# Step-size stage: seven norms on GpSimd, and eight squares of weights moved into attention pairs

### What is the reference?

```python
x = x + xattn(layernorm(x), ctx, ctx, 0, mask)      # 64 sequences of 64 tokens, 512 channels
x = x + ssm(layernorm(x), in_proj_w, conv_weight, ...)
x = x + ffn(layernorm(x), router_weight, router_bias, expert_bias)

# ssm, where the change acts
proj = einsum('bld,pd->blp', hidden_states, in_proj_w)     # hidden_states is layernorm(x)
dt = proj[..., -H:]                                        # H = 64 heads
dt_p = softplus(dt + dt_bias)
dA = exp(dt_p * -exp(A_log))
# a gated convolution, a scan over the tokens with dA and dt_p, a norm,
# and the output projection follow, for G = 8 groups of channels
```

### What was edited?

The norms of tiles 1 to 7 in stage B go from VectorE to GpSimd, where each is issued right behind its inverse root, before the other work of the turn. VectorE keeps the norm of tile 0. The squares of group 1 go from the eight turns of stage B to attention pairs 20 to 27, with their loads; the pairs 28 and 29, which ran in a loop, are written out. GpSimd's turns of stage B are written out too.

```diff
@@ a_turns
-            with engine.Fori(SPLITS + 4, PAIRS // 2 - 1) as r:
+            with engine.Fori(SPLITS + 4, SPLITS + 8) as r:
                 for par in range(2):
-                    turn(2 * r + par, r, par)
+                    turn(2 * r + par, r, par, again=(r - SPLITS - 4) * 2 + par, tile=r - SPLITS - 4)
+            for i in range(2 * SPLITS + 16, PAIRS - 2):
+                turn(i, i // 2, i % 2)
@@ stage B
-        def b_dve_norm(dve, u, first=False):
-            slot = acc_slot(u)
-            dve.wait_ge(b_rs.sem, b_rs.at(u, 1))
-            if not first:
-                dve.wait_ge(b_t.sem, b_t.at(u - 1, 4))
+        def b_dve_norm(dve):
+            slot = acc_slot(0)
+            dve.wait_ge(b_rs.sem, b_rs.at(0, 1))
             for q in range(4):
                 dve.tensor_scalar(b_xh[:, q, :], acc[:, slot * 4 + q, :], b_mv[:, q, 0:1], b_rstd[:, q:q + 1],
                                   ALU.subtract, ALU.mult).then_inc(b_xn.sem, 1)
+        def b_pool_norm(pool, u):
+            slot = acc_slot(u)
+            pool.wait_ge(b_rs.sem, b_rs.at(u, 1))
+            pool.wait_ge(b_t.sem, b_t.at(u - 1, 4))
+            pool.sem_inc(stand, 1)
+            for q in range(4):
+                pool.tensor_scalar(b_xh[:, q, :], acc[:, slot * 4 + q, :], b_mv[:, q, 0:1], b_rstd[:, q:q + 1],
+                                   ALU.subtract, ALU.mult).then_inc(b_xn.sem, 1)
@@ sync
                     load_x(sp, 2 * r + par + 2)
                     load_ctx(sp, 2 * r + par, par)
+                    load_square(sp, TILES + (r - SPLITS - 5) * 2 + par + 1)
...
                 store_da(sp, u, first)
-                load_square(sp, TILES + 1 + u)
@@ gpsimd
             pool_taps(pool, 0)
-
-            def b_turn(u, r, par, first=False, last=False):
+            b_pool_norm(pool, 1)
+
+            def b_turn(u, last=False):
                 if last:
                     pool.wait_ge(b_dt.sem, b_dt.at(u, 1))
                     pool.memset(w_o.bitcast(F32), 0.0).then_inc(c_init.sem, 1)
-                b_pool_zero(pool, u)
                 if not (last or late_turn(u)):
                     b_pool_rstd(pool, u + 2)
-
-            b_turns(pool, b_turn)
+                    b_pool_norm(pool, u + 2)
+                b_pool_zero(pool, u)
+
+            for u in range(TILES):
+                b_turn(u, last=u == TILES - 1)
@@ scalar, turn of attention
                 act_copy_probs(act, i, 0, 1, first)
                 if square is not None:
                     act_square(act, square, square, tile, 0)
+                if again is not None:
+                    act_square(act, TILES + again, again, tile, 1)
@@ scalar, turn of stage B
                 b_act_da(act, u, first)
-                act_square(act, TILES + u, u, r - par, 1)
@@ vector, turn of stage B
-                if not last:
-                    b_dve_norm(dve, u + 1)
                 b_dve_dt(dve, u, first)
```

More of the change, by code:

```diff
@@ L1514, in _, with turn @@
             pool_subtract(pool, 0, 0)
-            def turn(i, r, par, first=False, late=False, last=False, square=None, split=None, tile=None, total=False):
+            def turn(i, r, par, first=False, late=False, last=False, square=None, split=None, again=None, tile=None, total=False):
                 if not late:
@@ L1678, in _ @@
             a_turns(dve, turn)
-            b_dve_norm(dve, 0, first=True)
+            b_dve_norm(dve)
             b_dve_stats(dve, 1)
```

### Where does the old version spend its time?

How to read it: one execution, slowest core, us unless ns; L and a number is a source line. 1 busy time by engine, 2 the same in 40 slices (tenths; PEclk the granted TensorE clock), 3 DMA queues, 4 the chain that set the end, 5 groups by cost and what they waited for, 6 DMA issues and landing times. The chain is left out here.

```text
span 3352.8 us, 79869 instructions
## 1 busy us (share of the span) xinstructions
PE 3202.8 (96%) x27988; PEld 1738.4 (52%) x27988; DVE 2744.2 (82%) x4063; ACT 1928.7 (58%) x2938; POOL 918.5 (27%) x683
## 2 busy tenths in 40 slices
PE   7878878999999999999999999999999999999997
PEld 5656644555555555555555555555555555555553
DVE  8998997888888888888888888888888888888877
ACT  7898885555555555555555555555555555555556
POOL 7788822111111111111111211121112111111114
PEclk9999989999999999999999999999999999999998
DMA  2222143223323232234222423342223323332202
GB/s 81 61 79 70 46 156 99 82 81 90 119 83 83 89 120 83 83 89 120 83 83 83 127 83 83 83 127 83 83 83 114 95 80 80 114 95 83 70 28 101
DMA packets 141143, 299.51 MB, mean 89 GB/s; under 512 B 15008, under 2 KB 60704, under 8 KB 131872
## 3 DMA queue, kind: packets, MB, share of 16 engines
q1 hardware_dynamic: 138912, 290.44, 29.5%
q0 software_dynamic: 2176, 8.39, 0.8%
HBM read 247.93 MB, written 50.86 MB: 89 GB/s over the span
## 5 line engine op out<-in xcount | busy, mean ns | idle before, releaser
L786 PE MATMUL bank<-work 128*128 128x512 f16 x7680 | 1712.7, 379 | 0.0
L786 PEld LDWEIGHTS bank<-work 128*128 128x128 f16 x7680 | 736.5, 98 | 860.0 <-issue 1.6
L1051 DVE SCALAR_TENSOR_TENSOR work<-bank,cw,work 128x488 f32<-128x488 f32 (+2 forms) x1152 | 840.9, 730 | 201.6 <-ACT work L934 136.4
L834 PE MATMUL bank<-work 128*128 128x512 f16 x3120 | 706.2, 379 | 0.0
L939 ACT ACTIVATE work<-work 128x512 f32<-128x512 f32 x384 | 241.5, 629 | 723.9 <-DVE work L1051 723.4
L272 POOL TENSOR_TENSOR work<-work 128x896 f16<-128x896 f32 x72 | 162.5, 2258 | 1757.4 <-ACT work L267 1757.4
L934 ACT ACTIVATE work<-bank,cb,cw 128x512 f32<-128x512 f32 x384 | 297.3, 774 | 559.5 <-PE bank L786 559.5
L834 PEld LDWEIGHTS bank<-work 128*128 128x128 f16 x3120 | 305.6, 98 | 326.0 <-issue 1.6
L1064 DVE TENSOR_TENSOR_SCAN work<-work,eye 128x512 f32<-128x512 f32 x256 | 410.1, 1623 | 0.0
L1034 DVE SCALAR_TENSOR_TENSOR acc<-bank,work,acc 128x512 f32 (+1 forms) x260 | 194.2, 747 | 208.6 <-PE bank L834 208.3
L405 POOL TENSOR_TENSOR work<-work,small 128x1024 f32<-128x1024 f32 x128 | 242.6, 1897 | 58.1 <-DVE small L394 57.8
(11 more groups left out here) (150 smaller groups left out, 3363.9 us busy)
## 6 DMA issues: line engine op xcount, KB each, us to landing
work<-in_w_all SPq DMA_DIRECT2D x154, 448.0 KB, 4.5
work<-xt SPq DMA_DIRECT2D x64, 1024.0 KB, 4.8
work<-da SPq DMA_DIRECT2D x128, 512.0 KB, 6.9
w_split<-work SPq DMA_DIRECT2D x72, 320.0 KB, 7.1
work<-w_split SPq DMA_DIRECT2D x24, 512.0 KB, 4.3
wo_split<-work SPq DMA_DIRECT2D x72, 128.0 KB, 7.4
acc<-in_x SPq DMA_DIRECT2D x32, 256.0 KB, 3.1
work<-w_split SPq DMA_DIRECT2D x8, 1024.0 KB, 5.9
```

The lines of the kernel that those rows point to most:

```text
L786: mm = pe.matmul(b[:, :], w_g[:, w_part, n, k, :], xT[:, par, x_part, k, :], start=s == 0, stop=s == len(steps) - 1)
L834: mm = pe.matmul(bank[6 + q % 2][:, :], yn[:, y_part, t, q * P:(q + 1) * P], w_o[:, w_part, t, :], start=s == 0, stop=s == len(steps) - 1)
L1051: dve.scalar_tensor_tensor(out=o[:, :, s:], in0=h[:, :, 0:SEQ - s], scalar=cw[:, bass.ds(i, 1), tap], in1=o[:, :, s:], op0=ALU.mult, op1=A ...
```

### What were the times without the change?

| what | value |
|---|---|
| median of 3 runs | 3357.9 us (3356.06 to 3358.88) |
| profiled execution, its own time | 3354.55 us |
| its span in the profile | 3352.8 us |
| busy over the span: TensorE, VectorE, ScalarE, GpSimd | 96%, 82%, 58%, 27% |
| attention, pairs with squares (49.2 to 150.2 us): busy VectorE, ScalarE, GpSimd | 96.02, 96.59, 82.52 us of 101 |
| attention, pairs without (306 to 407 us): busy VectorE, ScalarE, GpSimd | 95.14, 85.96, 81.92 us of 101 |
| stage B (432 to 512 us): busy TensorE, VectorE, ScalarE, GpSimd | 57.55, 69.36, 63.15, 11.13 us of 80 |
| stage B: granted TensorE clock | 0.87 of full speed |

### What was expected?

VectorE was taken to hold the step-size stage, then the TensorE-ScalarE loop at 7.5 us a turn. Gains 10 + 1 + 4.5 less 1 for squares make 14.5 us: 3344 us, 8 in 10 between 3338 and 3352.

### Did it help?

The kernel now needs 0.59% more time.

The changed kernel takes 3376.45 us (median of 5 runs, 3375.18 to 3376.55) against 3356.06 us (5 runs, 3355.52 to 3358.88). The ratio is 1.0059, with a 95% interval of 1.0047 to 1.0071: slower by some 20 us, where 3344 us had been forecast.

A forecast was written before the change was run, and what follows sets the result against it.

The forecast's parts named there:

- The squares: Attention stage: eight pairs that carry the squares cost 1 us, 2.5 at most.
- the price: Step-size stage, GpSimd: four norms of a tile take 3.8 us, by the 1897 ns for 1024 elements.
- A second term of the same loop: Step-size stage: the transposes of the tile before, which gate GpSimd's norm, take 2.0 us.
- just this loop: Step-size stage: GpSimd's norm waits for the tile before's transposes (2.0 us); with 3.8 us for four norms, it fits.
- The way to the other side: At 1.9 us a norm piece, GpSimd's loop takes about 10 us a turn, kernel 3361 us; chance of slower 0.05.
- the sum's 7.5 us a turn: Step-size stage: the loop through TensorE and ScalarE, 7.0 us plus half a microsecond of handing over, sets the turn.
- a gain of 10 us in six turns: Step-size stage: each of six turns gets 1.6 us shorter, 10 us together.
- the first turn: Step-size stage: the first turn gains about 1 us.
- The end of the stage: End of the step-size stage: with squares done earlier, about 4.5 us of TensorE's 5.10 us idling go.
- The prediction's two rounds: Attention stage: two rounds of the same step, 12.6 against 12.4 us apart, taken to show that squares cost little.
- The later stages: Stages after the step-size stage: held by TensorE, they should only start earlier.

### Why was the prediction wrong?

The main cause is the norm on GpSimd. With the squares moved and the norms left on VectorE the kernel took 3351.6 us; with the norms on GpSimd as well, 3376.45. Two steps of the prediction failed there.

The first step that failed is the price. The prediction took four norms of 128x512 elements, the four pieces of a tile, as 3.8 us, half of GpSimd's subtraction of 128x1024 (1897 ns) for each. They took 8.2 to 8.6 us, 2.07 us each. The half would have been right for the operation that it was taken from: a subtraction of two tensors of 128x512 took 1.04 us. The norm is another operation, with one tensor and two scalars of the partition, and that form cost twice as much on GpSimd. A second term of the same loop was low too: the transposes that the next norm waits for were taken as 2.0 us, one reading of the kernel before, where they took 1.97 to 3.68 us by the tile; they took 3.0 to 3.7 us, 3.5 on average. The prediction had checked just this loop, the transposes of a tile and then the norm of the next into the same buffer, and found that it fits. With the measured sizes it comes to some 12 us, and the trace shows it: of the six norms that follow GpSimd's first, five were released by these transposes.

The way to the other side was named with the right mechanism and almost the right price, 1.9 us a piece, but held for unlikely (0.05 for slower). Its 10 us a turn were short of the 12.3 us that the six turns from the transposes of tile 1 to those of tile 7 took on average (450.58 to 524.11 us), and its 3361 us were short by 15.

The Trainium skill, in GPSIMD Engine Reference, section 4.1 (Engine selection), puts GpSimd at about half of VectorE's speed for two inputs and calls one-input work roughly line-rate. The part on one input does not hold here: the one-input norm took 2.07 us a piece on GpSimd and 0.48 us on VectorE (1.91 us for four), and on GpSimd the two-input subtraction was the cheaper one, 1.04 us. The measurement decides. No run has the same two-input operation on both engines; the nearest rows, 1.90 us for 1024 elements a partition on GpSimd and 2.29 us for 2048 on VectorE (a product of two tensors, stage C), are a factor of 1.7 apart.

The second step that failed is a loop that the prediction did not look at. A norm is also released by statistics that stand behind the softplus addition in VectorE's order, and that addition needs the transposes, the copies, the step-size product and the softplus of the tile whose norm was two earlier. In the trace this takes 16 us beside the norm's 8.6, in 24.6 us for two turns, so it is as long as the first loop, and taking away one of the two alone brings little. A second buffer, which takes away the loop that the prediction had looked at, shortened the turn only from 12.3 to 11.7 us. The kernel stayed at 3376.4 us, as the part behind the stage took 6.7 us longer in that run, for a cause that was not separated. With half of each norm left out, so that it takes 4.1 us, nearly the forecast 3.8, the turn was still 9.6 us and the kernel took 3355.8 us, like the kernel before (ratio 0.9997, 0.9987 to 1.0007): even near the price that was forecast, the change would have gained nothing over the kernel before. When VectorE then took the statistics ahead of the softplus addition, the kernel with half norms reached 8.1 us a turn and 3348.5 us. With the whole norm and two buffers the same reordering brought 3376.4 us down to 3370.7, at 11.0 us a turn; with the whole norm and one buffer it was not run.

So the sum's 7.5 us a turn, a gain of 10 us in six turns, became 12.3 us a turn and a loss of 18 us, and the first turn, forecast 1 us shorter, got 4 us longer. VectorE did shed the norm, and VectorE was the engine that set the pace before, but the work landed on a slower engine inside loops that no engine's busy time shows. TensorE, idling up to 7 us for a norm, was granted a lower clock (0.79 of full speed in the stage, 0.86 before), and its transposes took 3.5 us on average against 2.8; the runs do not tell how much of the loss this is by itself, since it comes with the waiting.

The other terms held. The end of the stage gave 4 us in TensorE's idling for the sum of squares (5.10 to 1.14 us), forecast 4.5. The squares cost nothing that shows in attention: the eight pairs took 102.7 us with them and 103.1 without, forecast 1 us. The prediction's two rounds, 12.6 us apart with squares and 12.4 without, were single readings: over eight rounds of each stretch of the kernel before it is 12.5 with and 12.7 without. The later stages, held by TensorE, only started later: 0.3 us of difference. What holds the turn at 8.1 us in the best order, and not at 7.5, was not separated.

### What carries over to other kernels?

A price for a new engine has to come from the same operation on that engine, not from a neighbour of the same size: 28 such operations in one trace show 2.07 us where 0.95 was put down. When work moves to another engine, follow the result through every in-order queue until it comes back, over more than one turn if the work runs a tile ahead; what counts is the length of that chain over the number of turns it spans. Where two such loops are nearly equal, an experiment that takes away one shows little, and both have to go before the gain is seen. And a change of two parts can hide a good one: the squares alone were worth 5 us.

### What did the runs show of the hardware?

On 128x512 elements in f32, GpSimd took 2.08 us for a subtraction and a multiplication by scalars of the partition, 1.93 us with constants in their place, 1.57 us for the subtraction alone and 1.04 us for a subtraction of two tensors, the second one spread from one value a partition. The price of the norm hardly depended on what VectorE did: 25 of its 28 operations took 2.07 to 2.09 us, while VectorE worked and while it idled. The other three took 2.36 to 2.41 us, and each of them began while VectorE was in its softplus addition, which reads two tensors from SBUF. That addition in turn took 0.79 and 1.18 us in place of 0.68 where it began within 0.6 us of the start of such an operation. All of this is some 1.5 us of the stage.
